# Causal attention of one core: key tiles taken in pairs, with row scores set between the scores

## The diff under test

The loops of TensorE, ScalarE and VectorE over the key tiles change, and with them the helpers that number the PSUM pairs.

- TensorE steps over two key tiles. It multiplies the values of both, then issues the first row part, the scores of tile k + 2, two more row parts, the scores of tile k + 3, and the remaining row parts. Where a step has no row parts, it alternates values and scores as before.
- The Wo products of both halves of the former block stand together in the step of tiles 2 and 3, and inside each half the order goes over the two key-value heads first, which lie on different halves of the array's rows, partitions 0 to 32 and 64 to 96.
- ScalarE copies both Wo results after the exponential of tile 3. VectorE takes the negated maxima, and the routing's parts, at every second tile, after the row maxima of both. The shares and moments of the former block come two tiles later.

```diff
--- before.py
+++ after.py
@@ -302,21 +302,21 @@
 
         def pair_number(i, k):
 
-            return tile_number(i, k) + 2 * max(0, i - 1) + (min(k - 2, 2) if i > 0 and k > 2 else 0)
+            return tile_number(i, k) + 2 * max(0, i - 1) + (2 if i > 0 and k > 3 else 0)
 
         def out_number(b, t):
 
-            return pair_number(b + 1, 2 + t) + 1 if b + 1 < NB else tile_number(NB, 0) + 2 * LAST + t
+            return pair_number(b + 1, 3) + 1 + t if b + 1 < NB else tile_number(NB, 0) + 2 * LAST + t
 
         def score_banks(r):
             return ps[:, 2 + r % 2 * 2:4 + r % 2 * 2, :]
 
         def out_slot(i):
 
-            return min(5, slots(i) - 1)
+            return min(7, slots(i) - 1)
 
         def stats_slot(i):
-            return min(8, slots(i) - 1)
+            return min(10, slots(i) - 1)
 
         LAST = NB - 1
         AHEAD = 3
@@ -782,8 +782,9 @@
                     exp_tile(i, k)
                     if i > 0 and k == 0:
                         out_copy(i - 1)
-                    if i > 0 and k in (2, 3):
-                        keep_output(i - 1, k - 2)
+                    if i > 0 and k == 3:
+                        for t in range(2):
+                            keep_output(i - 1, t)
                     n = tile_number(i, k)
                     if weight_of(n):
                         weight_high(n)
@@ -1219,13 +1220,16 @@
                         row_max(b, *fill_of(b, f))
                         if last:
                             block_max()
-                    for b in last_filled(n - 1):
-                        negated_max(b)
+                    if k % 2:
+                        for b in last_filled(n - 3) + last_filled(n - 2):
+                            negated_max(b)
                     if i > 0 and k == out_slot(i):
                         shares_of(i - 1)
                     if i > 0 and k == stats_slot(i):
                         out_moments(i - 1)
-                    routing_along(n)
+                    if k % 2:
+                        routing_along(n - 1)
+                        routing_along(n)
             shares_of(LAST)
             out_moments(LAST)
             mean_squares(LATER)
@@ -1438,8 +1442,8 @@
                 pe.wait_ge(ot_ready, b + 1)
                 r = out_number(b, t)
                 pair_free(r)
-                for g in range(NKV):
-                    for h in range(2):
+                for h in range(2):
+                    for g in range(NKV):
                         ins = pe.matmul(score_banks(r)[:, g, h * (C + 1):(h + 1) * (C + 1)],
                                         OT[VM * g:VM * g + VG, h * BT + t * P:h * BT + (t + 1) * P],
                                         WoA[VM * g:VM * g + VG, h, :], start=True, stop=True)
@@ -1527,17 +1531,31 @@
             for i in range(NB):
                 if i == 1:
                     pe.wait_ge(stacks_in[1], 16 * STACKS)
-                for k in range(slots(i)):
+                for k in range(0, slots(i), 2):
                     n = tile_number(i, k)
-                    for b, f, _ in row_fills(n):
-                        row_part(b, *fill_of(b, f))
-                    for b in last_filled(n - 1):
+                    fills = [fill_of(b, f) for w in range(2) for b, f, _ in row_fills(n + w)]
+                    blocks = [b for w in range(2) for b, _, _ in row_fills(n + w)]
+                    one_by_one = not fills and not (i > 0 and k == 2)
+                    values(i, k)
+                    if one_by_one:
+                        next_scores(i, k)
+                    values(i, k + 1)
+                    if i > 0 and k == 2:
+                        for t in range(2):
+                            through_wo(i - 1, t)
+                    for f in range(0, min(1, len(fills))):
+                        row_part(blocks[f], *fills[f])
+                    if not one_by_one:
+                        next_scores(i, k)
+                    for f in range(1, min(3, len(fills))):
+                        row_part(blocks[f], *fills[f])
+                    next_scores(i, k + 1)
+                    for f in range(3, len(fills)):
+                        row_part(blocks[f], *fills[f])
+                    for b in last_filled(n - 2) + last_filled(n - 1):
                         maxima(b)
                     routing_along(n)
-                    values(i, k)
-                    next_scores(i, k)
-                    if i > 0 and k < 2:
-                        through_wo(i - 1, k)
+                    routing_along(n + 1)
             for t in range(2):
                 through_wo(LAST, t)
             turn_rows(LAST)
```

## The computation

```python
# T = 3327 tokens, C = 128, NH, NKV, HD = 4, 2, 32
h = _rmsnorm(x, ln1_w)
q = (h @ wq.T)...; k = (h @ wk.T)...; v = (h @ wv.T)...      # rotary embedding on q and k
scores = einsum('bhtd,bhsd->bhts', q, k) / sqrt(HD)
scores = where(causal, scores, -1e30)
att = softmax(scores, axis=-1)
y = einsum('bhts,bhsd->bhtd', att, v)
x = x + y @ wo.T
flat = _rmsnorm(x, ln2_w)
probs = softmax(flat @ router_w.T); tp, ti = top_k(probs, 2) # then the experts
```

## The kernel as it stood

| what | value |
| --- | --- |
| time, median of 3 runs | 1089.09 us (1087.26 to 1094.09) |
| time of the profiled execution | 1082.31 us |
| its span | 1080.5 us |
| TensorE matmul busy, whole span | 854.9 us (79%) |
| VectorE busy | 734.4 us (68%) |
| ScalarE busy | 541.0 us (50%) |
| matmul busy in 500 to 560 us, within the attention | 58.05 us of 60 |
| ScalarE busy there | 33.34 us of 60 |
| VectorE busy there | 42.15 us of 60 |
| granted TensorE clock there | 1.00 of full speed |

### Profiler output for the unedited kernel

One profiled execution on the slowest core, in us unless ns is written; L12 is line 12 of the kernel. 1 busy time (PEld: TensorE's weight loads), 2 busy tenths in 40 slices (PEclk: granted clock), 3 DMA queues, 4 the chain that ended last, 5 costly groups with the idle time before them and its releaser, 6 DMA issues.

```text
span 1080.5 us, 19038 instructions
## 1 busy us (share of the span) xinstructions
PE 854.9 (79%) x6268; PEld 528.0 (49%) x6268; DVE 734.4 (68%) x1469; ACT 541.0 (50%) x836; POOL 385.5 (36%) x422
## 2 busy tenths in 40 slices
PE   3547999989895865789998899999989933877771
PEld 2335878878784642333334333343432212767761
DVE  4566999999997875547677787778762232455554
ACT  1226877878875231345555344544456631454440
POOL 4360121121212462133426516344144231455552
PEclk9767999999999896879999999999999975999995
DMA  8100544535442017999800001000000001121115
GB/s 336 44 0 2 200 182 148 233 128 216 166 167 88 12 32 216 164 155 154 136 2 1 1 11 35 16 1 18 14 0 22 5 5 50 35 63 57 56 47 190
DMA packets 54504, 92.01 MB, mean 85 GB/s; under 512 B 4218, under 2 KB 46078, under 8 KB 50576
## 3 DMA queue, kind: packets, MB, share of 16 engines
q1 hardware_dynamic: 50640, 83.99, 28.8%
q0 software_dynamic: 3776, 6.88, 1.8%
HBM read 63.67 MB, written 24.27 MB: 81 GB/s over the span
## 4 chain that ended last, share of the span: by engine, by line
PE 48%; issue 19%; DVE 16%; POOL 8%; ACT 5%; DMA 3%; DVEq 0%; SPq 0%; POOLq 0%; ACTq 0%
PE ps L1432 12%; PE ps L1575 7%; PE ps L1411 6%; PE ps L1316 6%; PE ps L1379 5%; PE ps L1329 4%; DVE cm L1004 4%; DVE U L918 3%; PE ps L1294 2%; PE ps L1331 2%; ACT Qs L808 2%; POOL adj_bytes L547 1%; POOL tmp L516 1%; POOL U L539 1%; POOL half_bytes L520 1%
## 5 line engine op out<-in xcount | busy, mean ns | idle before, releaser
L1004 DVE TENSOR_REDUCE cm<-ps 128x2 f32<-128x512 f32 (+1 forms) x364 | 224.7, 668 | 103.4 <-PE ps L1379 102.3
L751 ACT ACTIVATE tmp<-ps 128x1024 f32<-128x1024 f32 (+1 forms) x182 | 180.3, 993 | 220.6 <-PE ps L1411 173.2
L1432 PE MATMUL ps<-tmp,V 128*64 128x512 f32 (+1 forms) x728 | 195.2, 614 | 11.5 <-ACT tmp L751 7.4
L1329 PE MATMUL ps<-Qs,U 128*128 128x257 f16 x676 | 131.5, 274 | 18.2 <-DVE U L918 18.0
L1316 PE MATMUL ps<-half_bytes 128*128 128x256 f16 x1014 | 139.4, 275 | 1.4 <-DVE half_bytes L902 1.4
L918 DVE TENSOR_TENSOR U<-tmp,U 128x512 f16<-128x512 f32 x169 | 133.1, 787 | 0.0
L911 DVE SCALAR_TENSOR_TENSOR tmp<-adj_bytes,tmp 128x512 f32<-128x512 int32 x169 | 122.2, 723 | 4.1 <-ACT tmp L687 2.8
L1331 PE MATMUL ps<-Qs,U 128*128 128x129 f16 x676 | 122.3, 221 | 0.0
L1379 PE MATMUL ps<-Ks,Qs 128*128 128x256 f16 (+1 forms) x728 | 112.7, 278 | 7.6 <-DVE cm L1004 7.5
L687 ACT ACTIVATE tmp<-ps 128x512 f32<-128x512 f32 x169 | 100.7, 596 | 32.6 <-PE ps L1316 32.6
L692 ACT ACTIVATE U<-tmp 128x512 f16<-128x512 f32 x169 | 105.6, 625 | 17.0 <-DVE tmp L911 16.3
(11 more groups left out here) (163 smaller groups left out, 1184.8 us busy)
## 6 DMA issues: line engine op xcount, KB each, us to landing
adj_bytes<-in_adj SPq DMA_DIRECT2D x26, 1664.0 KB, 10.2
slot_rows<-blank SPq DMA_DIRECT2D x6, 2405.0 KB, 40.2
half_bytes<-in_w SPq DMA_DIRECT2D x3, 1536.0 KB, 9.7
Qs<-slot_rows SPq DMA_DIRECT2D x33, 130.0 KB, 2.3
adj_bytes<-in_rope SPq DMA_DIRECT2D x1, 3328.0 KB, 10.7
Qs<-half_bytes SPq DMA_DIRECT2D x12, 144.0 KB, 2.7
slot_outs<-Qs POOLq DMA_INDIRECT x66, 2.7
X<-in_x SPq DMA_DIRECT2D x2, 448.0 KB, 4.4
```

The costliest lines, as they stand in the source:

```text
L751: act.activation(dst, pair, ACT.Exp, scale=SCALE).then_inc(e_ready, 1)
L1004: dve.tensor_reduce(cm[:, t, 2 * g:2 * g + 2, j:j + 1].rearrange("p h j -> p (h j)"), row_bank(a_seen)[:, 0:2 * keys].rearrange("p (h k) - ...
L1329: pe.matmul(bank[:, 0:HW16], Gh[m % GRING][:, at:at + P], H16[:, 2 * j + w, :], start=(j == 0 and w == 0), stop=False, skip_group_check=True)
L1432: ins = pe.matmul(dst, V[:, 2 * j + u, g, :], src, start=k == 0, stop=k == slots(i) - 1, skip_group_check=True)
```

## On the chip

The edit cost 3.0% of the run time.

| kernel | median us | range of the runs | ratio, 95% interval |
| --- | --- | --- | --- |
| before | 1090.14 | 1087.26 to 1094.09 | 1 |
| changed | 1122.97 | 1121.02 to 1124.94 | 1.030, 1.026 to 1.034 |

The change makes the kernel 3.0% slower, 33 us. The profiled execution of the changed kernel took 1123.55 us (span 1121.7), that of the kernel before 1082.31 us (span 1080.5). That execution of the kernel before was 8 us quicker than its median, so the two traces lie 41 us apart where the medians lie 33 us apart.

What follows compares the result with a forecast made beforehand. It took TensorE, nearly always busy in the attention, as the bound. Grouped values 18 us, less 4, 6 and 5 for the exponential chain, plus 9 for Wo, gave a 12 us gain: 1077 us, range 1065 to 1091.

Steps and rivals of the forecast that it cites:

- Grouping the values: TensorE in attention: two tiles' values together drop one entry and one exit, about 0.26 us per pair, 18 us at most.
- Two exponentials in a row: Scores of k + 3 come last in a pair; chain of 3.96 us against about 3.9 of TensorE's work, costing some 4 us.
- the weight split: Where ScalarE also splits weights, 0.51 us more stands between the two exponentials: 12 pairs, 6 us lost.
- the copy of the block: At a block's start the finished block's copy, 0.6 us, lies in the exponential chain: about 9 blocks, 5 us lost.
- The Wo products were to gain 9 us: Wo's products on TensorE, 1.54 us per block, take half side by side on two row halves: 12 blocks, 9 us gained.
- The other side: Grouping saves little, exponential chain stalls every pair 0.3 us more: about 1102 us; chance of over 1% slower 0.11.

## Afterwards

### Why the prediction was wrong

The forecast was 1077 us and a gain of 12 us; the kernel lost 33 us. The main cause is that a step of two tiles took the slack of one tile from what runs beside the attention: the routing of finished blocks on VectorE and TensorE moved to every second tile, and ScalarE's routing operations stayed between two exponentials that now follow one another. Two kinds of wait of TensorE grew by 31 us together: for the exponential from 7.4 to 26.7 us, and before the router's product from about 1 to 12.8 us. The lower clock that came with the waits cost an estimated 15 us more, and the saved matmul work gave back 13. With the routing of each tile served on its own again, ScalarE's two routing operations one and two exponentials later and one reciprocal earlier, and the order of values, scores and Wo left as changed, the kernel took 1089.77 us against 1089.14 us before.

- **Grouping the values saves one entry and one exit in two, 0.26 us a pair.** Right in kind, smaller in size. A clean pair with five row parts went from 4.18 to 4.02 us, 0.16 us, or about 11 us for 71 pairs, where 18 were forecast. The values themselves saved 0.15 (1.87 against 2 x 1.01 us).
- **Two exponentials in a row hold up every pair, and the weight split and the copy of the block hold up more, 15 us in all.** The steady pairs had no wait. The sum put an estimated 0.15 us from the exponential's end to TensorE's start; in the longest wait it was 0.05 (593.15 to 593.20 us). The weight split itself made no wait. The copy made 10 waits of 4.0 us in all, near the 5 forecast. The exponential did hold TensorE, but in eight places. Five of them, 20.4 us, come from ScalarE standing in its queue, with the scores ready, behind a square root or an exponential of the router's logits for which VectorE had not finished the operand; one of 3.6 us comes from the load of a weight matrix. Moving the two routing operations back on ScalarE alone took the waits for the exponential to 10.0 us and the kernel to 1108.29 us. The Trainium skill, in "PSUM — Partial Sum Buffer", section "Engine vs sequencer instructions", calls the queues of ScalarE and VectorE strict FIFO; the trace agrees, the exponential of the next tile starting only at 592.14 us, behind the square root of 590.42 and the second table load of 590.74.
- **What the forecast left out: the services moved to every second tile.** This is the step that failed. The forecast named the exponential as the only force against the gain, and its sum has no term for the diff's moved calls, so it put them at nothing without a reason. In the change the transposed block and the router's product of the same block come in the same step, back to back, with VectorE's scaled copy between them: twelve waits, 12.8 us in all. Serving the first tile's part behind its own row parts cut these to 3.6 us and the kernel to 1101.04 us; matmuls were then busy at a clock of 0.50 for 29.9 us instead of 52.8, so an estimated 11 of these 22 us are clock. The converse agrees: the kernel before, with only these services moved, took 1107.72 us, 18.6 us more, and showed 14.1 us of such waits.
- **The clock was taken as 1.00 throughout.** Each of the seven waits of 3.6 us and more was followed by matmuls at 1.2 GHz, as four values records of 1.97 instead of 1.08 us after the wait of 5.6 us. Over the attention the mean fell from 0.97 to 0.94. That hides the cheaper pairs: matmul busy time stayed at 407.9 us against 405.6. The 15 us are an estimate, from 52.8 us of matmuls at a clock of 0.50 against 22.6 before; the clock was not varied by itself.
- **The Wo products were to gain 9 us.** The term was mis-sized. Its 1.54 us per block was a busy time that held stretches at the lower clock, and the two row halves side by side did not halve the rest. The 176 records went from 16.9 to 13.2 us of busy time; at full clock a block went from 2 x 0.65 to 1.10 us, so 2 to 4 us in all.
- **The other side was put at 1102 us, by longer exponential waits in every pair.** Not that: the waits are few and long and sit where the routing steps are. Its sum does not hold either: 30 us of stalls against a gain of 9 give 1110 us.

Where the forecast gain went, once the services have their slack: with the reciprocals of all blocks back in their place too, the kernel took 1090.93 us against 1088.78 before. In its trace matmuls are busy for 393.2 us of the attention instead of 405.6, but TensorE is idle for 51.8 us instead of 30.1. The largest part is the wait for the load of the third weight matrix, which sits behind the writes of blank rows: 11.2 instead of 1.7 us. Of these 9.5 us, 3.4 are TensorE's earlier arrival, a gain that the load does not let through, and 6.1 are a later end of the writes, which the order of the tiles is not known to cause. After that wait the clock was 0.50 for 6 us. The second part is the pair order's own: the values of a new block wait for the copy of the finished one, 4.9 us instead of 0.2. Waits for free banks are 4 us longer and those for the router's product 2 us. From the load to the last Wo products it took 337.2 us against 334.6, so the cheaper pairs did not show there either. What the pair order gives with that load moved out of the way was not tried and stays open.

### What to carry to other kernels

When a loop is unrolled by two for the sake of one engine, list every cross-engine round trip that rode on one iteration, and give each its own iteration again: two services of the same item in one step wait for each other, and a small operation between two tiles' exponentials makes the whole queue wait for its operand. Check also what the saved time runs into next, here a load behind a long stream of writes. Take the price of a group from rows at full clock, not from its mean.

### What the runs showed of the hardware

- A load asked for while six writes of blank rows, 14.4 MB, were under way, issued by the same engine, did not land earlier for being asked for earlier: asked for at 521.4, 522.3 and 525.3 us, it let ScalarE go on at 541.0, 534.9 and 538.8 us, 103 to 109 us after the first write. Asked for at 534.0 us, when the writes were nearly done, it took 6.4 us.
- In a wait of TensorE of 5.6 us the granted clock fell to half, and the first 3 us of work behind it ran at that clock; behind a wait of 11.2 us it was 6 us of work. Four values records took 1.97 instead of 1.08 us. Behind a wait of 2.5 us in the kernel before they took 1.08.
- Four row-part matmuls ahead of the values took 0.63 us to the start of the values in a pair, where the four before the scores took 0.43, so the entry cost 0.20 us. In the kernel before the four ahead of the values took 0.53 (643.95 to 644.48 us), an entry of 0.10. This is most of why a pair gave 0.16 and not 0.26 us.
